# Second first-layer products of a low-rank feed-forward part on 64 rows, in pairs, with copies of their moving rows in the rope tables' memory

### What does this kernel compute?

```python
P = jnp.einsum('bsd,dr->bsr', x, U1)             # 256 -> 64
H = jax.nn.gelu(jnp.einsum('bsr,rf->bsf', P, V1) + b1)   # 64 -> 1024
Q = jnp.einsum('bsf,fr->bsr', H, U2)             # 1024 -> 64
y = jnp.einsum('bsr,rd->bsd', Q, V2) + b2        # 64 -> 256
x = _layernorm(x + y, axis=-1)
```

### What was edited?

The second products of the first layer read only the high part of `P`, on 64 rows. Even feature groups read it in rows 0 to 63 of `p_fm`, odd ones in rows 64 to 127 of a copy, `p_up`, which VectorE writes (`raise_p`) into memory that held the rope tables `cos_t` and `sin_t`. The product of the low weights with the low part of `P` is left out. In each four the first products now stand ahead of the four second ones. The last two attention products stand ahead of block 0's first groups, and TensorE's loop over blocks 2 to 7 is written out.

```diff
--- before.py
+++ after.py
@@ -107,8 +107,9 @@
         vk_mask = sb("vk_mask", [P, VW])
         freq = sb("freq", [P, 1])
         minus_half = sb("minus_half", [P, TT])
-        cos_t = sb("cos_t", [P, B * T], F16)
-        sin_t = sb("sin_t", [P, B * T], F16)
+        tables = sb("tables", [P, B * T])
+        cos_t, sin_t = (tables[:, i * B * T // 2:(i + 1) * B * T // 2].bitcast(F16) for i in range(2))
+        p_up = tables[:].bitcast(F32R)
 
 
         probs = sb("probs", [P, 4, HC, T])
@@ -224,6 +225,7 @@
         s_x_hi, s_xs, s_c_hi, s_cs = map(sem, ("s_x_hi", "s_xs", "s_c_hi", "s_cs"))
         s_lin_hi = sem("s_lin_hi")
         s_att_hi, s_att_raw = sem("s_att_hi"), sem("s_att_raw")
+        s_p_up = sem("s_p_up")
         s_x1_hi, s_p_hi, s_qf_hi = sem("s_x1_hi"), sem("s_p_hi"), sem("s_qf_hi")
         s_ang, s_red = sem("s_ang"), sem("s_red")
         s_tab = sem("s_tab")
@@ -1069,6 +1071,14 @@
                 wait(dve, s_attt_ev, p)
                 dve.transpose(flat(att_raw[:]), flat(lin_tm[:])).then_inc(s_att_raw, 1)
 
+            def raise_p(i):
+
+                if i == 0:
+                    dve.wait_ge(s_q_rope, B)
+                    dve.wait_ge(s_k_rope, B)
+                dve.wait_ge(s_p_ev, 2 * i + 2)
+                dve.tensor_copy(p_up[R:P, i * FB:(i + 1) * FB], p_fm[0:R, i * FB:(i + 1) * FB]).then_inc(s_p_up, 1)
+
             def add2(p, src=BK[1]):
                 dve.wait_ge(s_wo_mm, p + 1)
                 dve.wait_ge(s_x1b, p + 1)
@@ -1179,9 +1189,16 @@
             stats2(LAST - 2)
             turn_pv(LAST - 1, 1)
             att_norm(LAST - 1)
+            raise_p(0)
+            raise_p(1)
             att_turn(LAST - 1)
+            raise_p(2)
+            raise_p(3)
             ev_p(LAST - 2)
+            raise_p(4)
             turn_pv(LAST, 0)
+            raise_p(5)
+            raise_p(6)
             add2(LAST - 1, FR[0])
             turn_pv(LAST, 1)
             att_norm(LAST)
@@ -1208,6 +1225,7 @@
                     dve.tensor_scalar(nm3[:, h], mv3[:, h, :, 0], -1.0, None, ALU.mult).then_inc(s_ve3, 1)
             ffn_block(0)
             ev_p(LAST)
+            raise_p(NFB - 1)
             with dve.Fori(1, NFB) as i:
                 ffn_block(i)
 
@@ -1589,18 +1607,20 @@
 
             pe.wait_ge(s_ff_lo, 2)
 
-            def h_ff(i, f):
-
-                wait_apart(pe, s_gelu, NF * i + f + 1)
-                out = SC[f % 4 // 2][:].rearrange("p h t -> p (h t)")[:, FB * (f % 2):FB * (f % 2) + FB]
-                for k in range(2):
-                    mm = pe.matmul(out, w_v1[k][:, f * P:(f + 1) * P], p_fm[:, bass.ds(i * FB, FB)],
-                                   start=(k == 0), stop=(k == 1))
-                mm.then_inc(s_h_mm, 1)
-
             def h_ff4(i, half):
-                for f in range(4 * half, 4 * half + 4):
-                    h_ff(i, f)
+
+                tok = bass.ds(i * FB, FB)
+                fs = range(4 * half, 4 * half + 4)
+                out = [SC[f % 4 // 2][:].rearrange("p h t -> p (h t)")[:, FB * (f % 2):FB * (f % 2) + FB] for f in fs]
+                for k, f in enumerate(fs):
+                    wait_apart(pe, s_gelu, NF * i + f + 1)
+                    pe.matmul(out[k], w_v1[0][:, f * P:(f + 1) * P], p_fm[:, tok], start=True, stop=False)
+                if half == 0:
+                    wait_apart(pe, s_p_up, i + 1)
+                for k, f in enumerate(fs):
+                    rows = slice(R * (k % 2), R * (k % 2) + R)
+                    pe.matmul(out[k], w_v1[1][rows, f * P:(f + 1) * P], (p_fm, p_up)[k % 2][rows, tok],
+                              start=False, stop=True).then_inc(s_h_mm, 1)
 
             def u2_ff4(i, half):
 
@@ -1638,12 +1658,9 @@
 
             pe.wait_ge(s_p_ev, 2)
             pe.wait_ge(s_exp, NQ * B - 1)
-            h_ff(0, 0)
-            h_ff(0, 1)
             pv(LAST, 6)
             pv(LAST, 7)
-            h_ff(0, 2)
-            h_ff(0, 3)
+            h_ff4(0, 0)
             h_ff4(0, 1)
             x2_t(LAST - 1)
             u2_ff4(0, 0)
@@ -1657,7 +1674,7 @@
             x2_t(LAST)
             u2_ff4(1, 0)
             p_ff(LAST)
-            with pe.Fori(2, NFB) as i:
+            for i in range(2, NFB):
                 ffn_block(i)
             u2_ff4(NFB - 1, 1)
             v2_ff(NFB - 1)
```

### What did one profiled run look like?

How to read it: one execution, slowest core, us unless ns; L and a number is a source line. 1 busy time by engine, 2 the same in 40 slices (tenths; PEclk the granted TensorE clock), 3 DMA queues, 4 the chain that set the end, 5 groups by cost and what they waited for, 6 DMA issues and landing times.

```text
span 555.6 us, 11447 instructions
## 1 busy us (share of the span) xinstructions
PE 505.5 (91%) x4044; PEld 346.3 (62%) x4044; DVE 389.3 (70%) x870; ACT 317.8 (57%) x457; POOL 341.9 (62%) x391
## 2 busy tenths in 40 slices
PE   6997899899999999999999999999987777999992
PEld 3885666667676766666676767676745334655561
DVE  6567877687877878787878787878797653435454
ACT  3552366465757565656565666656566468465650
POOL 6558094767677685858595959594946325342525
PEclk9999799999999999999999999999989789999998
DMA  8653102202130302030203021201101001122322
GB/s 264 151 104 105 43 17 77 72 2 60 51 91 4 91 22 89 6 104 10 84 9 103 12 80 31 81 30 43 34 1 34 21 2 57 63 108 100 127 99 109
DMA packets 29129, 35.98 MB, mean 65 GB/s; under 512 B 5720, under 2 KB 15320, under 8 KB 29080
## 3 DMA queue, kind: packets, MB, share of 16 engines
q1 hardware_dynamic: 28216, 34.37, 20.5%
q10 hardware_dynamic: 864, 0.95, 0.7%
HBM read 23.51 MB, written 8.65 MB: 58 GB/s over the span
## 4 chain that ended last, share of the span: by engine, by line
PE 60%; DVE 15%; issue 13%; POOL 7%; ACT 4%; DMA 1%; POOLq 1%; SPq 0%; DVEq 0%
PE FR L1221 21%; PE BK L1395 10%; PE BK L1221 8%; DVE nmax L1034 5%; PE SC L1344 5%; PE FR L1304 3%; PE FR L1296 3%; PE SC L1376 3%; DVE lin_tm L944 2%; PE FR L1423 2%; POOL rs L634 2%; POOL c_fm L639 2%; PE SC L1221 2%; DVE rden L940 2%; DVE x_fm_l L1021 1%
## 5 line engine op out<-in xcount | busy, mean ns | idle before, releaser
L742 ACT ACTIVATE probs<-SC 128x1024 f32<-128x1024 f32 x128 | 130.8, 1025 | 97.2 <-PE SC L1376 97.2
L1034 DVE TENSOR_REDUCE nmax<-SC 128x4 f32<-128x1024 f32 x128 | 155.8, 1218 | 24.3 <-PE SC L1344 23.1
L1395 PE MATMUL BK<-probs,v_aug 128*32 128x256 f32 x1024 | 70.7, 395 | 0.0
L543 POOL TENSOR_TENSOR rs<-ve,minus_half 128x2 f32<-128x2 f32 x16 | 11.2, 702 | 86.2 <-DVE nm L1082 86.2
L1344 PE MATMUL SC<-k_blk,q_grp 48*128 48x512 f16 x256 | 51.9, 402 | 13.4 <-DVE nmax L1034 13.4
L1376 PE MATMUL SC<-q_grp,k_blk 64*128 64x256 f16 x512 | 50.4, 277 | 3.0 <-ACT q_grp L699 1.6
L848 ACT ACTIVATE probs<-SC,b_ff 128x512 f32<-128x512 f32 x64 | 38.9, 688 | 17.9 <-PE SC L1597 17.7
L1395 PEld LDWEIGHTS BK<-probs,v_aug 128*32 128x32 f32 x1024 | 27.1, 111 | 26.0 <-issue 15.4
L1376 PEld LDWEIGHTS SC<-q_grp,k_blk 64*128 64x128 f16 x512 | 25.2, 97 | 20.3 <-ACT probs L742 3.5
L1344 PEld LDWEIGHTS SC<-k_blk,q_grp 48*128 48x128 f16 x256 | 12.4, 93 | 39.6 <-DVE nmax L1034 20.3
L634 POOL TENSOR_TENSOR rs<-ve,minus_half 128x2 f32<-128x2 f32 x16 | 11.1, 692 | 38.3 <-DVE nm L1208 38.3
(11 more groups left out here) (236 smaller groups left out, 1512.2 us busy)
## 6 DMA issues: line engine op xcount, KB each, us to landing
x_fm<-in_x_fm SPq DMA_DIRECT2D x16, 256.0 KB, 6.3
x_tm<-in_x_tm SPq DMA_DIRECT2D x16, 256.0 KB, 5.4
x_kept<-x2b SPq DMA_DIRECT2D x16, 256.0 KB, 2.3
x_tm<-x_kept SPq DMA_DIRECT2D x16, 256.0 KB, 2.7
out<-c_fm SPq DMA_DIRECT2D x16, 256.0 KB, 2.0
c_fm<-in_c_fm SPq DMA_DIRECT2D x15, 256.0 KB, 6.5
k_blk<-k_rope SPq DMA_DIRECT2D x128, 16.0 KB, 1.8
cos_t<-rope_tables SPq DMA_DIRECT2D x8, 128.0 KB
```

The costliest lines, as they stand in the source:

```text
L742: act.activation(probs[:, j % 4], (SC[j % 2] if b == LAST else SB)[:], ACT.Exp, scale=SCALE).then_inc(s_exp, 1)
L1034: dve.tensor_reduce(nmax[:, t, :, 2 * q:2 * q + 2], src[:].rearrange("p (s f) t -> p s f t", s=2), AX.X, ALU.max, negate=True).then_inc(s_ ...
L1395: mm = pe.matmul(BK[q // 2][HP * k:HP * (k + 1), (q % 2) * T:(q % 2 + 1) * T], v_aug[b % NB][:, t, HC * q + k], probs[:, j % 4, k], start= ...
```

### How fast was the old version?

| what | value |
|---|---|
| median of 3 runs | 558.06 us (555.49 to 558.21) |
| the profiled execution | 557.4 us, its span 555.6 us |
| mean granted TensorE clock | 0.971 |
| TensorE busy | 505.5 us (91% of the span) |
| VectorE busy | 389.3 us (70%) |
| ScalarE busy | 317.8 us (57%) |
| GpSimd busy | 341.9 us (62%) |
| the 64 first products with the high weights (L1597) | 26.9 us busy, 420 ns each |
| the 64 second products with the low weights (L1597) | 25.3 us busy, 395 ns each |
| the 128 second-layer products (L1613) | 30.8 us busy, 604 ns each |

### Faster or slower?

New time over old: 0.9962, so close to no change.

| | before | after |
|---|---|---|
| median | 556.76 us (554.55 to 558.35, 20 runs) | 554.28 us (553.01 to 557.22, 20 runs) |
| the profiled execution's span | 555.6 us | 552.4 us |
| TensorE busy | 505.5 us | 502.0 us |
| TensorE weight loads busy | 346.3 us | 338.1 us |
| VectorE busy | 389.3 us | 395.5 us |

The ratio of after to before is 0.9962, with a 95% interval of 0.9951 to 0.9973. That is 2.1 us of 556.76, with 1.5 to 2.7 inside the interval; the two medians lie 2.5 us apart. 4.5 us were forecast, from 558.06, a median of three runs. Over 20 runs the kernel before has 556.76.

What follows compares the result with a forecast made beforehand. TensorE was taken to set the pace in steady feed-forward blocks, busy 9.30 of 9.30 us. Seven blocks at about 0.58 us (4.1 us) plus 0.4 us from block 0 gave 558.06 - 4.5 = 553.6 us, range 550.3 to 557.0.

Steps and rivals of the forecast that it cites:

- A pair of 512 columns takes 0.23 us instead of 0.47: Feed-forward second products: 64-row neighbours on two row halves overlap, removing 4 x 0.23 = 0.93 us of TensorE time a block.
- Changes between row shapes may take another 0.1 us: Steady feed-forward block on TensorE: switching between row shapes may take about 0.1 us of the 0.68 us left.
- The first gelu starts 0.70 us later in the block, and a wait of 0.25 us opens ahead of the output products: Steady block: four first products ahead delay gelus, ACT copy and VectorE's subtraction; TensorE waits about 0.25 us, leaving 0.68.
- Block 0 gives 0.4 us: Block 0: last attention products move under the table-load wait; later gelus take most back, leaving 0.4 us gained.
- The eight copies on VectorE are free: VectorE: the eight added copies fall into its waits and cost nothing on the path.
- The way to the other side, pairs that do not overlap: 64-row float32r pairs run serially, saving nothing; row changes and later gelus add 0.2 us a block, about 560 us; slower: 0.09.

### Why was the prediction right about the direction and wrong about the size?

The kernel became 0.38% faster (0.9951 to 0.9973 as a ratio), because in each steady block of 512 tokens of the feed-forward part paired 64-row products save 0.93 us of TensorE's time, and three added changes between row shapes take 0.58 us of it back. A change of row shape, or border, is a place where the next product's weights have another number of rows or columns; the three added ones are between 128 and 64 rows. What is left, 0.34 us in each of seven blocks, is 2.4 us. With the second products on 64 rows but not paired, a block took 9.87 us: 0.93 us more than with pairs (8.94), 0.58 us more than with all 128 rows in the same order (9.29).

The time of 554.28 us lies inside the forecast range of 550.3 to 557.0, and 0.7 us from the 553.6 forecast. Part of that closeness is luck. The forecast took off 4.5 us from 558.06, the median of three runs, and the kernel before has 556.76 over 20. The gain of 2.1 us is about half of the 4.5. A change within 0.5% is what came, and it had a chance of 0.23 against 0.68 for faster. Inside a block, too, two errors partly covered each other: the forecast charged 0.25 us for a wait that did not open and 0.1 us for borders, 0.35 together, and the borders alone cost 0.58.

- *A pair of 512 columns takes 0.23 us instead of 0.47, so TensorE is spared 0.93 us of work in a block.* Right, and exact: 9.87 - 8.94 = 0.93 us. The two products of a pair start within 0.01 us of each other. The Trainium skill, in "TensorE: Matmul & The Clock Gate", Part 3, The mechanism, shows products on different row groups, there of 32 rows each, that start about 4 ns apart; the trace agrees for groups of 64 rows, as far as its steps of 10 ns tell.
- *Changes between row shapes may take another 0.1 us.* This is the term that failed. A change costs 0.19 to 0.20 us and the block has three more of them, so the term was 0.58 us. With four more changes still (each pair behind its own two first products) a block took 9.75 us, another 0.81. One half of a change is a gap of 0.1 us behind the last product of the old shape. The other half is a first product of the new shape that is 0.1 us longer. Its weight load starts only together with it, instead of 0.23 us ahead; that this is the reason for the 0.1 us is a reading of the trace and was not tested by itself. The trace of before had both: the last product ahead of the second layer was followed after 0.32 us instead of 0.23 (506.43 to 506.75), and the first product behind it took 0.50 us instead of 0.39:

```profile
506.43 0.39 PE L1597 MATMUL SC<-p_fm,w_v_l 128*128 x1
506.75 1.94 PE L1613 MATMUL FR<-probs,w_u 128*64 128x512 f32 x8
508.62 0.50 PE L1597 MATMUL SC<-p_fm,w_v_h 128*128 x1
508.95 0.39 PE L1597 MATMUL SC<-p_fm,w_v_l 128*128 x1
```

The 0.1 us had no count of the added borders behind it, and stood for a whole block. The Trainium skill has the rule in "TensorEngine Tiling (Array Packing)", Tiling Modes, Key Properties: a change of tiling mode, and not only of tile, drains TensorE; the trace agrees, at 0.2 us a change.
- *The first gelu starts 0.70 us later in the block, and a wait of 0.25 us opens ahead of the output products* (which the forecast calls second-layer products). The first half is right: the gelus start 1.66 us behind the block's first product (511.82 to 513.48) instead of 0.77 (504.69 to 505.46), 0.89 us later, of which 0.2 are a border. The wait did not open. ScalarE's copy did start right behind the gelus, and VectorE's subtraction ended at 508.17 us. Its result would have let the output products start at 508.23, by the 0.06 us that lie between the two where TensorE does wait for it (541.82 to 541.88). They started at 508.33, 0.33 us behind the last pair, exactly as far as the second layer starts behind the last pair of the other half (513.28 to 513.61), where no such wait exists. So the borders had made TensorE late enough for the operand to be there, and this term and the one before were not independent: the wait that was charged could only open if the borders were cheap. With the new order alone and all 128 rows a block took 9.29 us, as before.
- *Block 0 gives 0.4 us.* Not seen: from the last attention projection of the steps to block 1 it took 13.68 us before and 13.78 after. The attention products did move under the load of ScalarE's table, and the transposes that follow block 0's first layer started 7.98 us behind that projection instead of 8.82. But TensorE then waited 0.88 us for ScalarE's copy `x_fm`, which stands behind all eight gelus of the block:

```profile
472.45 1.13 PE L1441 MATMUL FR<-x_fm,w_u 128*128 128x256 f32 x4 [0.88 <-ACT x_fm L727]
```

The gelus themselves run in two fours with a pause of 1.14 us. The order in fours is not all of it, as with all 128 rows in the same order the stretch took 13.42 us, 0.26 less than before; with 64-row products it took 13.78, paired, and 13.79, unpaired. With each pair behind its own two first products it took 12.19 us. These are single executions.
- *The eight copies on VectorE are free.* Nothing speaks against it: without them the kernel took 554.71 us (ratio to before 0.9967, against 0.9962 with them) and a block 8.94 us.
- *The way to the other side, pairs that do not overlap.* It did not happen, as the pairs overlap. But its price of 0.2 us a block was understated: the kernel with unpaired 64-row products took 562.21 us, ratio 1.0103, and not 0.4% over before, and its block was 0.58 us longer. It held the same undersized term.

The sum with measured terms is 7 x (0.93 - 0.58) = 2.4 us and nothing from block 0, against 2.1 us measured (0.38% of 556.76, with 1.5 to 2.7 inside the interval). The 3.2 us between the two spans hold 0.87 us more, ahead of block 0, where the one execution had a granted clock of 0.79 between 449 and 457 us and the other 1.00.

### What carries over to other kernels?

Price a change that gives products another shape by the borders it adds, and not only by the products it shortens: here each border cost 0.2 us, nearly as much as the 0.23 us that one pair saves, so two pairs between two borders (0.47 us against 0.40) would barely pay by these figures. Group as many products of one shape as the buffers allow, and put a border where one stands already, as in the half that runs into the second layer: it became 0.27 us shorter (2.06 to 1.79), while the other half and the output products behind it became 0.07 us shorter together. And where two delays would meet at the same instruction, take the longer one and do not add them.

### What did the runs show of the hardware?

- A change between 128-row and 64-row float32r products costs TensorE 0.19 to 0.20 us at a granted clock of 1.00: 0.58 us for three in a block, 0.81 us for four.
- None of it shows as idle time of TensorE: three kernels with the same sixteen first-layer products in a block spent 8.94, 9.75 and 9.87 us on it, all of it counted as busy. What shows it is the idle time of the weight loads (0.36 us, "issue") and a first product of 0.49 us among others of 0.39.
- What the profile names as the end of such an idle time need not have held it up. It named VectorE's subtraction ahead of the output products, but they started 0.16 us behind its end, and only 0.06 us behind it where they did wait.
- Two float32r products of 64 rows and 512 columns, with their weights, run side by side at the pace of one, 0.23 us a pair in the difference between 9.87 and 8.94 us.
